# Eight-core transformer-block kernel: new orders for the rounds, the drain and the weight passes of its first attention, and for the products in the rounds of its second

### Which function is being tuned?

```python
x = x + _L0_xattn_ref(_layernorm(x, axis=-1), ctx_512, ...)
x = x + _L0_ffn_ref(_layernorm(x, axis=-1), ...)
x = x + _L1_xattn_ref(_layernorm(x, axis=-1), ctx_512, ...)
x = x + _L1_ffn_ref(_layernorm(x, axis=-1), ...)
x = x + _L2_xattn_ref(ctx_512, _layernorm(x, axis=-1), ...)
x = x + _L2_ffn_ref(_layernorm(x, axis=-1), ...)
x = x + _L3_xattn_ref(_layernorm(x, axis=-1), ctx_512, ...)
x = x + _L3_ffn_ref(_layernorm(x, axis=-1), ...)
```

```python
q_big = jnp.einsum('bshk,hkq->bshq', q_hk, w_kc_q)
q_big = _apply_rope(q_big, sin_q, cos_q)          # first attention only
q_r = jnp.einsum('bshq,hqr->bhsr', q_big, W_qr)
scores = jnp.einsum('bhsr,bhlr->bhsl', q_r, k_r)
attn = jax.nn.softmax(scores, axis=-1)
ctx_c = jnp.einsum('bhsl,bld->bhsd', attn, kv_r)
ctx_lat = jnp.einsum('bhsd,hkd->bhsk', ctx_c, w_kc_kv)
return ctx @ Wo.T
```

### What does the change do?

In the first attention:

- TensorE's rounds: the weighted product moves from behind the narrow one to ahead of it, up to round 9; the queries move from even to odd rounds; transposes come ahead of the output, and in the rounds 10 and 11 the weighted product stands between transposes and output.
- Fuse steps 5 and 6 move from ahead of the loop into round 0, step 7 into round 2 (`FILL_AT`), on TensorE and ScalarE.
- The weight sums come a round earlier (`SUMS_AT`), and the passes stand at other rounds (`QUANT_AT`): the first matrix in 3, 4 and 5, all three of the second in 7, 8 and 9, where the third of them stood behind the loop. From round 8 on a pass stands ahead of the normalization and no longer behind it. Two passes are left behind the loop.

In the second attention the weighted product moves to between scores and narrow product in rounds 5 to 9, and ScalarE copies the probabilities ahead of the exponentials in every round. At the start of the second FFN one `keep_clock` product stands ahead of the router's logits.

```diff
+WARM_FFN_LOGITS = 2
-SUMS_AT = (2, 4, 6)
-QUANT_AT = ((4, 5, 7), (8, 9))
+SUMS_AT = (1, 3, 5)
+QUANT_AT = ((3, 4, 5), (7, 8, 9))
...
+        FILL_AT = {0: FUSE_FILL[2:4], 2: FUSE_FILL[4:]}
...
                 if f == 0:
                     pe.wait_ge(sem("mixing_loaded"), 16)
+                else:
+                    keep_clock(WARM_FFN_LOGITS, PB[3])
...
                 if l == 0:
                     queries(0)
-                    fuse(0, FUSE_FILL[1:])
+                    fuse(0, FUSE_FILL[1:2])
...
                     if 0 <= t - 2 < PAIRS:
                         scores(t - 2)
+                    if 0 <= t - 4 - l < PAIRS and t < PAIRS + 2:
+                        weighted(t - 4 - l)
                     if 0 <= t - 1 < PAIRS:
                         narrow(t - 1)
-                    if l == 0 and 0 <= t - 4 < PAIRS:
-                        weighted(t - 4)
...
-                    if l == 0 and 0 <= t - 5 < PAIRS:
-                        output(t - 5)
+                    if l == 0 and t in FILL_AT:
+                        fuse(0, FILL_AT[t])
...
-                    if l == 0 and t % 2 == 0 and t // 2 + 1 < NHG:
-                        queries(t // 2 + 1)
+                    if l == 0 and t % 2 and (t + 1) // 2 < NHG:
+                        queries((t + 1) // 2)
                     if 0 <= t - 3 - l < PAIRS:
                         transposes(t - 3 - l)
-                    if l == 1 and 0 <= t - 5 < PAIRS:
+                    if l == 0 and PAIRS + 2 <= t < PAIRS + 4:
+                        weighted(t - 4)
+                    if l == 0 and 0 <= t - 5 < PAIRS:
+                        output(t - 5)
+                    if l == 1 and 0 <= t - 5 < PAIRS and t >= PAIRS + 2:
                         weighted(t - 5)
...
                         passes(t)
                         rope(t)
+                    elif l == 0:
+                        passes(t)
                     if 0 <= t - 2 - l < PAIRS:
                         norm(t - 2 - l)
-                    if l == 0 and t >= PAIRS:
-                        passes(t)
...
                 if l == 0:
-                    weights_quantized(WQ_ORDER[1], 2)
                     for step in range(2):
                         weights_quantized(WQ_ORDER[2], step)
...
-                    if l == 1 and t > PAIRS and 0 <= t - 4 < PAIRS:
+                    if l == 1 and 0 <= t - 4 < PAIRS:
                         probabilities(t - 4)
                     if 0 <= t - 2 < PAIRS:
                         exps(t - 2)
...
-                    if 0 <= t - 3 - l < PAIRS and not (l == 1 and t > PAIRS):
-                        probabilities(t - 3 - l)
+                    if l == 0 and 0 <= t - 3 < PAIRS:
+                        probabilities(t - 3)
```

8 lines of the change are left out of this document (5 added, 3 removed).

### What did one profiled run look like?

The page is one execution under the profiler, slowest core; times in us unless marked ns, Lnnn a source line. Parts: engine busy times, 40 slices in busy tenths (PEclk is TensorE's granted clock), DMA queues, the critical chain, the costliest instruction groups (busy, mean ns, idle before and its releaser), DMA issues.

```text
span 215.0 us, 4433 instructions; the slowest of 8 cores (212.0 to 215.0 us)
## 1 busy us (share of the span) xinstructions
PE 190.8 (89%) x1285; PEld 141.2 (66%) x1285; DVE 128.4 (60%) x372; ACT 118.2 (55%) x265; POOL 55.1 (26%) x42
## 2 busy tenths in 40 slices
PE   0978999999999899999959889878899878999995
PEld 0534688887778688787547467545565556588883
DVE  2355999986202458777486575533776448957620
ACT  2138876833545677745541685467866629355230
POOL 1016898920010000000001001109000544937200
PEclk9999999999999999999975899999999999999999
DMA  4999999999999999999964065000500032083300
GB/s 90 286 329 335 321 378 296 327 328 319 356 334 332 356 326 337 343 269 236 216 197 169 2 187 209 2 0 0 198 0 2 6 111 84 0 296 98 98 2 24
DMA packets 8471, 41.91 MB, mean 195 GB/s; under 512 B 960, under 2 KB 1792, under 8 KB 6272
## 3 DMA queue, kind: packets, MB, share of 16 engines
q1 hardware_dynamic: 8448, 41.63, 60.6%
HBM read 41.50 MB, written 0.13 MB: 194 GB/s over the span
## 4 chain that ended last, share of the span: by engine, by line
PE 71%; DVE 12%; issue 8%; ACT 4%; POOL 1%; DMA 1%; DVEq 1%; ACTq 0%; POOLq 0%
PE banks L572 11%; PE banks L552 11%; PE banks L635 4%; PE banks L682 4%; PE banks L621 4%; PE banks L652 4%; PE banks L674 4%; PE banks L609 3%; PE banks L459 3%; PE banks L563 3%; PE banks L664 3%; PE banks L640 2%; PE banks L470 2%; PE banks L530 2%; POOL rstd L1405 1%
## 5 line engine op out<-in xcount | busy, mean ns | idle before, releaser
L552 PE MATMUL banks<-WGr,XTr 128*128 128x512 f32 (+1 forms) x144 | 36.6, 404 | 0.1
L1387 POOL TENSOR_TENSOR WGr<-ringGU,WGr 128x1024 fp32r<-128x1024 f32 x12 | 30.8, 2567 | 1.0 <-ACT WGr L1174 1.0
L552 PEld LDWEIGHTS banks<-WGr,XTr 128*128 128x128 f32 x144 | 27.0, 188 | 5.9 <-issue 0.7
L1174 ACT CAST WGr<-ringGU 128x1024 fp32r<-128x1024 f32 x24 | 24.4, 1043 | 6.7 <-PE banks L552 5.0
L572 PE MATMUL banks<-ringD,WORK 128*128 128x256 f32 (+1 forms) x112 | 26.6, 381 | 0.0
L572 PEld LDWEIGHTS banks<-ringD,WORK 128*128 128x128 f32 (+1 forms) x112 | 20.2, 190 | 2.8 <-issue 0.7
L1396 POOL TENSOR_TENSOR WGr<-ringGU,WGr 128x512 fp32r<-128x512 f32 x12 | 16.4, 1365 | 12.6 <-ACT WGr L1174 7.8
L1405 POOL TENSOR_TENSOR rstd<-vare,minus_half 128x1 f32<-128x1 f32 x9 | 5.2, 583 | 55.5 <-ACT twork L1143 30.1
L1296 ACT ACTIVATE WORK<-banks,WORK,rstd 128x256 f32<-128x256 f32 x32 | 17.8, 560 | 2.4 <-DVE WORK L999 1.4
L935 DVE SCALAR_TENSOR_TENSOR WORK<-banks,score,WORK 128x176 f32<-128x176 f32 (+12 forms) x46 | 14.3, 369 | 4.5 <-PE banks L552 2.5
L986 DVE TENSOR_TENSOR WORK<-banks,cosq 96x512 f32<-96x512 f32 x8 | 5.5, 687 | 17.3 <-PE banks L621 17.1
(11 more groups left out here) (233 smaller groups left out, 353.3 us busy)
## 6 DMA issues: line engine op xcount, KB each, us to landing
ringGU<-in_w SPq DMA_DIRECT2D x14, 1024.0 KB, 8.3
ringD<-in_w SPq DMA_DIRECT2D x14, 512.0 KB, 11.7
rawB<-in_B SPq DMA_DIRECT2D x4, 960.0 KB, 20.5
rawB<-in_B SPq DMA_DIRECT2D x4, 896.0 KB, 13.1
rawA<-in_A SPq DMA_DIRECT2D x4, 896.0 KB, 18.3
ringGU<-in_w1ffn SPq DMA_DIRECT2D x3, 1024.0 KB, 22.9
rawA<-in_Wq SPq DMA_DIRECT2D x4, 512.0 KB, 16.1
rawA<-in_Kq SPq DMA_DIRECT2D x4, 384.0 KB, 18.4
```

The costliest lines, as they stand in the source:

```text
L552: last = mm(bank[:, 0:width(g)], XTr[:, x, k, :], WGr[:, m % 2, y, w, k * GW:k * GW + width(g)], start=(k == 0 and x + y == 0), stop=(k == ...
L1174: sc.copy(WGr[:, m % 2, 0, w, :], ringGU[:, ring_slot(f, g), w * KD * GW:(w + 1) * KD * GW]).then_inc(sem(("gate_high", "up_high")[w]), 1)
L1387: g_.tensor_tensor(WGr[:, m % 2, 1, 1, :], ringGU[:, ring_slot(f, g), o:2 * o], WGr[:, m % 2, 0, 1, :].bitcast(F32), ALU.subtract)\
```

### What were the times without the change?

| | us |
|---|---|
| median of 3 runs (216.47 to 217.20) | 216.78 |
| the profiled execution | 216.51 |
| its span on the slowest core (core 1) | 215.0 |
| spans of all cores | 212.0 to 215.0 |
| TensorE busy on core 1 | 190.8 (89%) |
| VectorE, ScalarE, GpSimd busy | 128.4, 118.2, 55.1 |

### Did it help?

Change in run time: -2.3%.

The changed kernel takes **211.59 us** (median of 8 runs, 211.36 to 211.89), the kernel before took 216.6 in the same series (six runs); the ratio is 0.977 (0.975 to 0.978). Two more runs of the kernel before, 227.59 and 229.34 us, fell in a slower state, which other kernels met too, and such runs are left out of all comparisons here. The forecast was 210.6 with a range of 209.0 to 213.8. The profiled execution took 211.36 us, with a span of 209.8 on core 1.

What follows compares the result with a forecast made beforehand. TensorE's chain of waits in both attentions, plus a clock fall after a long wait, was taken as the bound. Base 214.7 less 4.1 (1.0 + 1.0 + 1.2 + 0.9) gave 210.6 us, range 209.0 to 213.8.

Steps and rivals of the forecast that it cites:

- The clock: End of first attention: longest wait shrinks from 1.83 to about 0.75 us, so fallen cores stay at 2.4 GHz.
- a chance of 0.25, that it falls somewhere else: Rival: the clock still falls on some core, there or in the stage behind; 212.4 us, chance 0.25.
- The last maximum: First attention's end: a VectorE pass no longer holds up the last maximum; gain 1.0 us.
- The drain: First attention, last maximum to residual sum: two passes instead of four behind the last normalization, TensorE's path ends last; gain 1.2 us.
- The rounds of the first attention: Reordered rounds remove 1.9 us of waits for the rotation and add 0.9 us of waits; net gain 1.0 us.
- The second attention: Rounds 5 to 9 reordered: about 1.2 us ahead at the last scores, part given back; gain 0.9 us.
- One change less in five rounds is 1.0: Second attention: moving the weighted product saves one change of array use, 0.2 us, in each of five rounds.
- The slower rival: Weighted product waits for ScalarE's copy in rounds 4 to 9; slower from 0.83 us a round; 219.3 at 1.3; chance 0.07.
- The rival that ScalarE's copies pace the rounds: First attention's loop gains 0, the second attention keeps 0.4 us; 212.1 us, chance 0.13.
- The base: Slowest core without the clock loss is like core 0: 213.2 + 1.5 = 214.7 us before gains.
- What was to be seen: Profile signs: clock near 1.000, weighted product's waits below 0.5 us, first residual sum 4 to 5 us earlier on core 1.
- Costed at nothing: Moved fill steps and the loads behind them, distance of weight sums and magnitudes, product ahead of the second FFN's logits: 0 us.

Runs made afterwards that it cites:

- fill_wait: The kernel before, with three products nobody reads put ahead of the weighted product that waits 1.83 us at the first attention's end: 214.43 us, ratio 0.990.
- all_split: The changed kernel with four moves on ScalarE: three of copies in the first attention, the FFN weight cast one round later in the second: 211.64 us.
- u_loop: The changed kernel with the first attention's rounds in the old order on TensorE and ScalarE, weight sums a round later, passes in rounds 4-6 and 7-9: 213.0 us.
- sec_act: The changed kernel with only TensorE's order in the second attention as before; ScalarE keeps its new order: 212.1 us.
- sec_pe: The changed kernel with only ScalarE's order in the second attention as before; TensorE keeps its new order: 216.31 us.
- long_wait: The changed kernel with one more weight-matrix pass (1.28 us) ahead of the last normalization instead of behind it: 213.9 us.

### Why was the prediction right, and where it wasn't?

**The clock** was read rightly. It fell with the long wait, and it stays up without it; fill_wait shows that this alone is 2.2 us of the median. What I had as a chance of 0.25, that it falls somewhere else, occurs in fill_wait (at the second FFN), where only this one wait is filled.

**The last maximum**, 1.0 us: 0.99 measured.

**The drain**, 1.2 us: 0.75. The path is the one that I listed, and 7.3 us were too few for it. From the maximum to the normalized row it takes 3.17 us as forecast. Then come four handovers from engine to engine of 0.18 to 0.26 us (105.06 to 112.85 in the timeline above), 0.92 in all, for which the term "latencies 0.4" stood, and the outputs take 1.23, not 1.1. The copy that I named as late next is indeed ahead of the probability copy, and taking it away brings 0.6 us (all_split).

**The rounds of the first attention**, 1.0 us: 0.15. This step failed, at "what is added". The 1.9 us of waits for the rotation went as said. But 1.9 came back, not 0.9: the weighted product starts 0.63, 0.41 and 0.29 us later behind its scores than without a wait in rounds 4, 5 and 6 (the idle times are 0.56, 0.33 and 0.22), where I had 0.4 and 0.3 in rounds 4 and 5, and the scores of pair 6 start 0.55 us late, because their query's copy stands behind exponentials that wait for a late maximum; that wait isn't in my list at all. u_loop shows that the order is needed all the same, since it makes room for the pass whose gain I counted under the maximum and the drain. My sum gave both terms their full worth, as if one didn't pay for the other.

**The second attention**, 0.9 us: 0.6, and for another reason than I gave. The rounds of 2.73 us and their short transposes and outputs are there, and sec_act confirms the 0.2 us for one change of use. "One change less in five rounds is 1.0" failed as a gain on the path: sec_act has the whole 0.6 us without it. The wait in round 5 that ScalarE's earlier copy removes, in my working a side effect, is what remains at the end. The give-back lay where I put it, in the cast ahead of the probability copy (all_split), 0.20 us where I had 0.35, but it eats all that the order gains.

**The slower rival** was priced at 0.83 us of wait a round for ScalarE's copy. In the changed kernel TensorE starts 0.3 to 0.63 us late for it, in three rounds. Its mechanism is real: sec_pe is it, in the second attention, with 0.7 to 1.2 us a round. The rival that ScalarE's copies pace the rounds gave 212.1, nearer to the result than the forecast; for the first attention's rounds it describes best what happened.

**The base.** I took core 0's 213.2 us for that of a core that loses nothing. It contains 0.7 us that other cores don't have (45.56 to the last scores instead of 44.84), with a standstill inside the narrow product of round 8, and the slowest core after doesn't have them either. Without it the base would have been 214.0, and 214.0 less the measured 2.5 is 211.5. So 1.6 us of gain too many and a base 0.7 too high left the forecast 1.0 us low. That it came so near is in part luck, as the two errors have opposite signs.

**What was to be seen.** The residual sum of the first attention comes 2.4 us earlier on core 1 (3.0 from that core's own start of the stage), not 4 to 5, and the longest wait of the weighted product is 0.6 us, not below 0.5; the other signs that I named for the clock, the maximum and the rounds are there.

**Costed at nothing.** The loads moved behind the fill steps arrive in time: the drain step L455 (L457 now) has no wait. In the second attention pair 7's transposes do wait for a copy, 0.20 us; pair 6's transposes wait 1.1 us for the normalization instead of 0.6.

### What carries over to other kernels?

Before adding up gains in a software pipeline, write down for each round which engine is next in line behind the one that is relieved, and how much slack it has; a freed wait is worth that slack and no more. An order on one engine is a pair with the order of the copies on the other: in the second attention ScalarE's half alone gains 0.6 us, TensorE's alone loses 3.9. And a long wait of TensorE (1.8 to 2.2 us here) can cost twice, once by itself and once by the clock behind it; the second cost went with three products that filled the wait.

### What was not expected of the hardware?

- The clock's fall comes in two lengths, at the same place and in the same kernel: 10.2 us at 0.50, which costs a core 3 to 4 us, and 3.4 us at 0.50, which costs 0.8 to 1.0 (long_wait: drain of 10.0 to 10.4 us on the five cores that fell, 9.17 on the other three).
- A VectorE instruction beside a GpSimd product took 1.14 us instead of 0.34, on the path.
- Distances between two instructions mostly agree to 0.05 us between cores and runs at full clock, while the moment at which a core reaches the first attention varies by 2 us; so a change of 0.3 us can be read from one profile, though not from a median of times.
